# Edge layer: four sums of the second layer's products are issued ahead of the second weight pair, four ahead of the third

## The diff under test

Each half of the second part of the sums moves ahead of the weight pair that it followed. The destinations' matmuls stay in front, the windows' matmuls behind.

```diff
                 weights(0, 1, net=1)
                 if has(lo, -1):
                     destinations(k + (b + 1) // RING, (b + 1) % RING, i + 1, None if lo is None else lo + 1)
+                sum_b(1, range(0, 4))
                 weights(2, 3, net=1)
-                sum_b(1, range(0, 4))
+                sum_b(1, range(4, 8))
                 weights(4, 5, net=1)
-                sum_b(1, range(4, 8))
                 windows(0)
                 windows(1)
                 weights(6, 7, net=1)
```

## The program it belongs to

```python
w = _mlp(emb, fc1_w1, fc1_w2)              # first layer's weights, 512 an edge
s_t = a1 * (einsum('eu,euw->ew', s1, Wss) + einsum('eu,euw->ew', vdot1, Wvv))
v_t = a1 * (einsum('eu,euw->ew', s1, Wsv)[:, :, None] * sh1[:, None, :]
            + einsum('euk,euw->ewk', v1, Wvs))
w2 = _mlp(emb, fc2_w1, fc2_w2)             # second layer's weights, 384 an edge
scal = a2 * (einsum('eu,euw->ew', s_t, Ass) + einsum('eu,euw->ew', vdot2, Avv))
gates = a2 * (einsum('eu,euw->ew', s_t, Bss) + einsum('eu,euw->ew', vdot2, Bvv))
vecs = a2 * (einsum('eu,euw->ew', s_t, Csv)[:, :, None] * sh1[:, None, :]
             + einsum('euk,euw->ewk', v_t, Cvs))
edge_out = concatenate([tanh(scal), (vecs * tanh(gates)[:, :, None]).reshape(E, 24)], 1)
return segment_sum(edge_out * norm[:, None], edge_dst, num_segments=num_nodes)
```

## The kernel as it stood

| | before |
|---|---|
| time, median of 3 runs (lowest to highest) | 6064.83 us (6060.33 to 6065.9) |
| time of the profiled execution | 6066.03 us |
| its span | 6064.2 us |
| busy, share of the span: TensorE / VectorE / ScalarE / GpSimd | 69% / 77% / 41% / 70% |
| the same from 3200 to 4000 us, within the edge layer | 91% / 92% / 64% / 74% |
| VectorE idle in front of line 1358 (`prodb<-p_w,in_b`), whole span | 197.9 us, 197.1 of it released by TensorE's line 1095 |

### One profiled run, no edit

One profiled execution on the slowest core, in us unless ns is written; L12 is line 12 of the kernel. 1 busy time (PEld: TensorE's weight loads), 2 busy tenths in 40 slices (PEclk: granted clock), 3 DMA queues, 4 the chain that ended last, 5 costly groups with the idle time before them and its releaser, 6 DMA issues. The chain is left out here.

```text
span 6064.2 us, 131893 instructions
## 1 busy us (share of the span) xinstructions
PE 4195.2 (69%) x29794; PEld 3405.3 (56%) x29794; DVE 4658.2 (77%) x10510; ACT 2490.3 (41%) x7406; POOL 4231.5 (70%) x4582
## 2 busy tenths in 40 slices
PE   3243343444434332899999999999999999999997
PEld 2122222222222221777777777777777777777776
DVE  3355655566656556899999999999999999899995
ACT  1000000000000000566666666666666666666663
POOL 4777777777777731777777777777777777777771
PEclk9966666666666665999999999999999999999997
DMA  4222222222222214777777777777777777777772
GB/s 103 46 58 61 60 58 63 61 63 63 58 62 58 55 23 106 165 165 166 168 166 162 168 165 168 164 165 165 166 166 164 168 167 166 164 167 166 164 168 65
DMA packets 629210, 739.45 MB, mean 122 GB/s; under 512 B 383640, under 2 KB 526744, under 8 KB 626808
## 3 DMA queue, kind: packets, MB, share of 16 engines
q0 software_dynamic: 166400, 384.48, 34.4%
q1 hardware_dynamic: 462376, 351.18, 20.7%
HBM read 313.88 MB, written 94.20 MB: 67 GB/s over the span
## 5 line engine op out<-in xcount | busy, mean ns | idle before, releaser
L977 POOL DMA_INDIRECT source<-table,idx_b x1664 | 1727.4, 1038 | 708.4 <-issue 472.5
L458 POOL DMA_INDIRECT rows<-table,idx_c x1664 | 1609.3, 967 | 573.1 <-issue 506.8
L1095 PE MATMUL p_sumb<-prodb,ident 128*128 128x192 f32 x6656 | 1264.2, 334 | 1.0 <-DVE prodb L1289 1.0
L1095 PEld LDWEIGHTS p_sumb<-prodb,ident 128*128 128x128 f32 x6656 | 1163.5, 196 | 83.2 <-issue 6.4
L1080 PE MATMUL p_w<-prod,ident 128*128 128x192 f32 x6656 | 1189.7, 327 | 6.8 <-DMA prod<-prod 6.7
L528 PE MATMUL win<-hot,rows 128*35 128x128 f32 x3328 | 653.0, 376 | 752.5 <-DVE hot L764 732.8
L1058 PE MATMUL p_w<-w_part,hid 96*128 96x512 bf16 (+1 forms) x3328 | 928.4, 361 | 328.5 <-DVE prod L1310 268.2
L1080 PEld LDWEIGHTS p_w<-prod,ident 128*128 128x128 f32 x6656 | 1114.2, 190 | 72.0 <-DMA prod<-prod 11.0
L528 PEld LDWEIGHTS win<-hot,rows 128*35 128x35 f32 x3328 | 502.7, 159 | 973.8 <-issue 617.4
L776 DVE TENSOR_TENSOR acc<-acc,win 35x128 f32 x1664 | 465.3, 280 | 468.2 <-issue 257.5
L1304 DVE TENSOR_TENSOR prod<-p_w,v 128x768 f32<-128x768 f32 x832 | 789.9, 949 | 12.3 <-PE p_w L1080 12.1
(11 more groups left out here) (173 smaller groups left out, 4136.1 us busy)
## 6 DMA issues: line engine op xcount, KB each, us to landing
prod<-prod POOLq DMA_DIRECT2D x416, 768.0 KB, 6.1
dst_row<-local_d SPq DMA_DIRECT2D x208, 512.0 KB
hid<-hid_d SPq DMA_DIRECT2D x208, 384.0 KB
hid_d<-high SPq DMA_DIRECT2D x312, 128.0 KB
nodes<-parts_d SPq DMA_DIRECT2D x1664, 24.0 KB
rows<-table,idx_c POOLq DMA_INDIRECT x1664, 2.5
hid_d<-middle SPq DMA_DIRECT2D x208, 128.0 KB
source<-table,idx_b POOLq DMA_INDIRECT x1664
```

The lines of the kernel that those rows point to most:

```text
L458: pool.indirect_dma_start(rows[:, s, t], None, table, bass.IndirectOffsetOnAxis(ap=idx_c[:, s, t:t + 1], axis=0)).then_inc(rows_landed[s][ ...
L977: pool.indirect_dma_start(source[:, b, t], None, table1, bass.IndirectOffsetOnAxis(ap=idx_b[:, b, t:t + 1], axis=0)).then_inc(source_lande ...
L1095: mm = pe.matmul(p_sumb[:, h * HT * OB:(h + 1) * HT * OB], ident[:], prodb[:, h, :, u, 0:OB], start=(u == 0), stop=(u == 7))
```

## On the chip

The edit saved 2.4% of the run time.

| | before | after |
|---|---|---|
| time, median (lowest to highest) | 6064.44 us (6060.33 to 6065.9) | 5916.32 us (5915.47 to 5919.19) |
| ratio, 95% interval | | 0.9758 [0.9741, 0.9775] |
| span of the profiled execution | 6064.2 us | 5914.5 us |
| VectorE busy / not busy in it | 4658.2 / 1406.0 us | 4718.5 / 1196.0 us |
| a round at the loop's edge / another round | 18.94 / 16.47 us | 17.04 / 16.09 us |

The kernel became 2.4% faster, 148 us. The last line of the table is worked out: a round is the distance from one start of VectorE's first message step (line 1375, once a round; the two message steps, lines 1375 and 1380, work on the finished sums) to the next in the timeline. The loop's edge is the passage from one pass of the loop's body to the next, so one round in four contains it; the means are over 49 such rounds and some 150 others, without the first and last few.

The account below looks back on a forecast made before the run. VectorE was taken as closest to bounding the edge layer, busy about 92%. Savings of 94 us (156 rounds) and 52 us (52 edge rounds), 146 together, less a little returning as waits, gave 5922 us, range 5872 to 5990.

Parts of the forecast that it names:

- The forecast's mechanism: Second layer's sums on TensorE: four (1.47 us) fill its idle gap, the others end at 4020.8 instead of 4022.2 us.
- The ordinary rounds: 0.6 us each, 94 us: In 156 rounds away from the loop's edge, VectorE's wait on the sums goes, saving 0.6 us each, 94 us.
- what comes back: TensorE and GpSimd need about 15 us of a 16.3 us round themselves, so a little returns as other waits.
- The loop's edge: 1.0 us each, 52 us: In 52 rounds, one in four, about 1.0 us of VectorE's longer wait on the sums is saved, 52 us.
- the clock: At the loop's edge, below full clock, sums take 2.25 us instead of 1.47; second weight pair some 0.4 us late.
- The way to slower: TensorE's sums take 2.25 us every round, second weight pair 0.4 us late, nothing gained: 83 us, 6148 us; slower 0.04.

## Afterwards

### Why the prediction was right, and which of its terms were not

**The main cause.** The forecast was 5922 us, and the kernel took 5916.32. VectorE comes closest to bounding the edge layer (busy for 92% of the time between 3200 and 4000 us before, 98% after), and before the change it waited 197.1 us over the run, in front of the third pair of the second layer's products, for TensorE to finish summing the half of the buffer that this pair writes again. After the change TensorE sums half of it in a gap of 0.89 us in which it had stood idle, and the rest ahead of the third weight pair; the sums end before VectorE is ready, and the whole wait is gone (in front of that line VectorE is idle for 1.3 us in all).

**Both moves were needed.** With only the first four sums moved the kernel gained 31 us: the third weight pair had to wait 1.08 us until VectorE had used the first, and the last sums stood behind it. With only the last four moved ahead of the third weight pair it gained 46 us: VectorE then waited 0.57 us a round on average for that weight pair, and was busy for 37 us more, for the reason told next. Both together gain 148 us, about twice the sum of the two. The forecast's mechanism was four sums in the gap and the rest ahead of the third pair, and these runs bear it out.

**The ordinary rounds: 0.6 us each, 94 us, was too much.** In the 150 rounds or so that lie away from the loop's edge the mean fell from 16.47 to 16.09 us, 0.38 us, about 57 us together. The wait of 0.72 us went, as forecast; the term that was mis-sized is what comes back, which the forecast took to be a little, as other waits. What came back was longer work. VectorE's busy time grew from 4658.2 to 4718.5 us, 60 us, since two small steps that read both inputs from SBUF (the message steps, lines 1375 and 1380) now run beside GpSimd's elementwise instructions in nearly every round, which before had partly run while VectorE waited: their means went from 408 to 606 ns and from 375 to 527 ns, (198 + 152) ns x 208 rounds = 73 us, of which slightly shorter products give some back. In the kernel before the first of them took 343 to 355 ns in the 164 rounds where it ran clear of those instructions, and 635 ns in the mean of the 44 where it didn't. With these two steps moved behind the fourth pair in the kernel after, nearly clear of GpSimd, they took 344 and 358 ns, and the kernel 5876.85 us.

The Trainium skill, in "SBUF — State Buffer", section "Who interferes with whom", says that a VectorE instruction with two SBUF inputs contends with a GpSimd instruction that reads SBUF, and that one with at most one SBUF input, outside the two-port modes, doesn't. The trace agrees: VectorE's products with one factor from PSUM kept their length (551 and 548 ns), and GpSimd was slowed too (line 1019 from 425 to 517 ns).

**The loop's edge: 1.0 us each, 52 us, was too little.** The mean of 49 such rounds fell from 18.94 to 17.04 us, 1.90 us, 93 us together. The step that was mis-sized is the clock: the forecast took the lowered clock of one edge (sums of 2.25 us, a second weight pair 0.4 us late) for every edge, before and after. Before, 31 of the 49 had it and took 19.51 us in the mean; the 18 at full clock took 17.97. After, none has it, and VectorE waits there neither for the sums nor for the second pair. So the 1.90 us divide in about half: 0.98 us (18.94 to 17.97) is the lowered clock, which no longer occurs, and 0.92 us (17.97 to 17.04) is what the change saves at full clock, 0.72 us of waiting on the sums and 0.53 us of waiting for ScalarE's copy of the first layer's sums, less 0.33 us of longer work.

Two runs with the old order bear on the clock. With three matmuls of no use put into the gap, the clock was lowered at 15 of the 49 edges, rounds at the edge gained 0.6 us and the others nothing. With a second buffer, so that VectorE doesn't wait for the sums at all (and, to make room, one shared buffer for three small tiles), ordinary rounds came to 16.09 us as well, but the clock was lowered at 44 of the 49 edges (at the one shown TensorE idled 1.99 and 0.82 us and then ran at half clock for some 7 us), and the round at the edge took 19.62 us; all in all that kernel gained 18 us. So the release of the buffer explains the ordinary rounds, and at the edge the order on TensorE counts. Less idling makes the lowered clock rarer; why it falls at one edge and not at the next stays open, since in before TensorE idled 1.66 and 0.86 us at an edge where it fell and 1.47 and 0.85 us at one where it didn't.

**The account.** The terms of the sum, 94 us for the ordinary rounds and 52 us for the edges, came out as 57 and 93; one was too large by about as much as the other was too small, so that the total was met, 146 against 148 us, is luck. The mechanism and the direction are borne out by the two runs with one move each. In VectorE's time: 197.1 us of waiting on the sums removed down to at most 1.3, 14 us less idle time elsewhere (1406.0 - 1196.0 = 210.0 in all), less 60.3 us of longer work, gives 149.7 us, the difference of the two spans.

**The way to slower** that the forecast named was TensorE at the lower clock in every round, with the second weight pair late. It didn't come: in the round shown the pair was there 0.9 us before VectorE wanted it, as worked out, and the clock was lowered at no edge.

### What to carry to other kernels

Where an engine waits for a buffer, look at what else the releasing engine has queued ahead, and whether it idles on something that the release doesn't need; but moving one piece only moves the wait to the next item of the queue, so work out the whole queue up to the release. A removed wait isn't all profit: see which instructions of other engines ran during it, since the same instructions may now run beside the work that moves up. And where the granted clock falls in some rounds and not in others, count its price as something that the change may remove or deepen, not as a constant, and look at more than one such round.

### What the runs showed that was not expected

At the loop's edge TensorE's clock is sensitive to the order of work: the kernel with a second buffer, in which VectorE no longer waits for the sums, had a granted clock of 0.95 between 3200 and 4800 us, against 0.98 before, and lost 0.68 us at each edge in the mean while it won 0.38 us in each of the other rounds. A lowered clock there costs a round about 1.5 us (19.51 against 17.97 us in before). And GpSimd's and VectorE's instructions on SBUF lengthen each other when they interleave: VectorE's line 1375 by 198 ns, GpSimd's line 1035 from 410 to 604 ns in the mean. The message steps aren't the only ones: with them moved away line 1035 still took 593 ns, and in 206 of 208 rounds it then ran beside VectorE's line 1289, which also reads two inputs from SBUF.
